# A new order of the steps of a retention layer on VectorE, TensorE and ScalarE

**Profile.** One profiled execution on the slowest core, in us unless ns is written; L12 is line 12 of the kernel. 1 busy time (PEld: TensorE's weight loads), 2 busy tenths in 40 slices (PEclk: granted clock), 3 DMA queues, 4 the chain that ended last, 5 costly groups with the idle time before them and its releaser, 6 DMA issues.

```text
span 985.6 us, 26543 instructions
## 1 busy us (share of the span) xinstructions
PE 835.4 (85%) x8607; PEld 626.8 (64%) x8607; DVE 759.1 (77%) x1935; ACT 667.6 (68%) x1370; POOL 563.2 (57%) x801
## 2 busy tenths in 40 slices
PE   4898899999999778288888787999999999997884
PEld 3565666666657778256666666666666666656883
DVE  4688788888887777367666766688888888978885
ACT  2588788888876577234444444788888888884773
POOL 4135566665746577435555556246757575746676
PEclk9999999999999899689999999799999999998998
DMA  9994796000006576300000000000000000045681
GB/s 278 379 413 62 217 416 263 11 21 11 21 13 184 170 238 191 97 1 2 0 0 0 0 2 1 1 2 13 22 11 21 11 22 11 17 132 179 196 237 56
DMA packets 41812, 96.64 MB, mean 98 GB/s; under 512 B 5224, under 2 KB 25470, under 8 KB 37260
## 3 DMA queue, kind: packets, MB, share of 16 engines
q1 hardware_dynamic: 36236, 83.11, 26.0%
q0 software_dynamic: 5504, 12.63, 3.6%
HBM read 43.64 MB, written 53.13 MB: 98 GB/s over the span
## 4 chain that ended last, share of the span: by engine, by line
PE 41%; DVE 21%; issue 18%; POOL 11%; ACT 3%; DMA 3%; DVEq 2%; SPq 1%; POOLq 0%; ACTq 0%
DVE mx L1357 9%; PE duo L576 8%; PE duo L632 7%; PE duo L569 3%; DVE qk_lo L1346 2%; POOL out L1931 2%; PE duo L641 2%; DVE att_un L1682 2%; PE duo L840 2%; PE duo L570 2%; PE duo L723 2%; PE duo L905 2%; POOL x_mid L1931 2%; PE duo L843 2%; POOL xs L1923 1%
## 5 line engine op out<-in xcount | busy, mean ns | idle before, releaser
L1357 DVE TENSOR_REDUCE mx<-duo 128x4 fp32r<-128x1024 f32 x256 | 312.3, 1220 | 70.2 <-PE duo L576 65.3
L1047 ACT ACTIVATE probs<-duo 128x1024 f32<-128x1024 f32 x256 | 263.1, 1028 | 58.2 <-PE duo L582 55.1
L576 PE MATMUL duo<-stacks 32*128 32x256 f32 x1024 | 133.2, 337 | 35.7 <-DVE mx L1357 30.0
L632 PE MATMUL duo<-probs,v_st 128*32 128x256 f32 x2048 | 142.1, 397 | 0.3
L582 PE MATMUL duo<-q_st,stacks 32*128 32x256 f32 x1024 | 131.4, 335 | 0.1
L576 PEld LDWEIGHTS duo<-stacks 32*128 32x128 f32 x1024 | 80.5, 191 | 71.7 <-issue 41.3
L569 PE MATMUL duo<-qk_hi,sel_r 128*128 128x256 f32 x256 | 83.6, 347 | 8.8 <-DVE qk_lo L1346 8.8
L1827 POOL TENSOR_TENSOR a_ln<-mv_ln,eps_ln 128x2 f32<-128x2 f32 x32 | 6.3, 195 | 146.7 <-DVE mv_ln L1322 146.5
L723 PE MATMUL duo<-w,xs 128*128 x608 | 78.2, 284 | 4.5 <-DVE hidden L1524 1.8
L632 PEld LDWEIGHTS duo<-probs,v_st 128*32 128x32 f32 x2048 | 54.5, 111 | 42.3 <-issue 4.3
L582 PEld LDWEIGHTS duo<-q_st,stacks 32*128 32x128 f32 x1024 | 77.9, 188 | 1.4 <-ACT probs L1047 0.5
(11 more groups left out here) (219 smaller groups left out, 2202.3 us busy)
## 6 DMA issues: line engine op xcount, KB each, us to landing
x_sorted<-ret SPq DMA_DIRECT2D x2, 17476.0 KB, 52.5
wbuf<-w_pack SPq DMA_DIRECT2D x38, 512.0 KB
ret<-x_sorted SPq DMA_DIRECT2D x22, 257.0 KB, 3.4
stacks<-x_sorted SPq DMA_DIRECT2D x12, 257.0 KB, 3.7
wside<-w_pack SPq DMA_DIRECT2D x38, 66.0 KB
w_pack<-wbuf SPq DMA_DIRECT2D x2, 1024.0 KB, 7.6
decay_rows<-prow SPq DMA_DIRECT2D x1, 1536.0 KB
xs<-x_sorted SPq DMA_DIRECT2D x4, 257.0 KB, 3.9
```

The source lines that it names most:

```text
L576: return pe.matmul(score_bank[h % 2][:, t * SEQ:(t + 1) * SEQ], q_st[r:r + 32, g, t * P:(t + 1) * P], k_st[r:r + 32, g, :], start=True, st ...
L632: last = pe.matmul(pv_bank[32 * j:32 * j + 32, cols], v_st[:, t, h, :], probs[:, h % RING, t, :], start=(t == 0), stop=(t == TT - 1))
L1047: act.activation(probs[:, h % RING:h % RING + 2, :, :], duo_now[:].rearrange("p (n t q) -> p n t q", n=2, t=TT), ACT.Exp, scale=SCALE).the ...
L1357: dve.tensor_reduce(rows, score_duo[:].rearrange("p (n t k) -> p n t k", n=2, t=TT), AX.X, ALU.max, negate=True).then_inc(max_done, 1)
```

**Starting point.**

| what | value |
|---|---|
| time, median of 3 runs | 988.34 us (987.29 to 991.01) |
| the profiled execution | 987.68 us |
| its span in the profile | 985.6 us |
| TensorE matmuls busy, whole span | 835.4 us (85%) |
| VectorE busy, whole span | 759.1 us (77%) |
| ScalarE busy, whole span | 667.6 us (68%) |
| GpSimd busy, whole span | 563.2 us (57%) |
| stretch from 408 to 585 us, the retention layer: TensorE / VectorE busy | 146.10 / 117.88 us of 177 |
| the same stretch: ScalarE / GpSimd busy | 71.94 / 88.41 us of 177 |

**Task.**

```python
x = x + 0.5 * ffn(layernorm(x))          # attention, 16 heads, then one of 4 experts per token
x = x + retention(layernorm(x))          # the layer of the change
x = x + 0.5 * ffn(layernorm(x))

def retention(h):                        # per sequence: 256 tokens, 8 heads
    q, k, v = split(h @ W_qkv, [128, 256], axis=-1)
    q, k = rotary(q, sin, cos, scale), rotary(k, sin, cos, 1.0 / scale)
    s = einsum('bhtd,bhsd->bhts', q, k) * 16 ** -0.5 * decay_mask   # causal, one decay per head
    out = einsum('bhts,bhsv->bhtv', s, v)
    normed = group_norm(out)             # each token and head, 32 values
    return (silu(h @ W_g) * normed) @ W_proj
```

**Modification.** The steps in body(i) stand in another order on three engines; GpSimd's order stays. No operation is added or removed, and no buffer changes. On VectorE the rotations of the next sequence come right behind the first two masks, ahead of the residual addition and the sum of squares; the gate comes later, behind the layer norm steps. On TensorE the output projection is done one body later, behind the next projections of queries and keys; gates and values come between the two weighings; the transposes of the weighed values to tokens, which stood behind the queries and keys of the next body, come at the end of the body. On ScalarE the copy of the gated values moves to the end. The steps woven into the third layer are numbered anew.

```diff
 TensorE, body(i):
                         if s == 0 and live(i + 1, 0):
                             queries_keys(i + 1)
-                        elif s == 1 and live(i - 1, 0):
-                            out_to_tokens(i - 1)
+                        elif s == 1 and live(i - 3, 0):
+                            project(i - 3)
                         elif s == 2 and live(i, 0):
                             scores(i, 1)
-                        elif s == 3 and live(i + 1, 0):
+                        elif s == 3 and live(i, 0):
+                            weigh(i, 0)
+                        elif s == 4 and live(i + 1, 0):
                             gates(i + 1)
-                        elif s == 4 and live(i, 0):
-                            weigh(i, 0)
-                        elif s == 5 and live(i, 0):
+                        elif s == 5 and live(i + 1, 0):
+                            values(i + 1)
+                        elif s == 6 and live(i, 0):
                             weigh(i, 1)
-                        elif s == 6 and live(i + 1, 0):
+                        elif s == 7 and live(i + 1, 0):
                             scores(i + 1, 0)
-                        elif s == 7 and live(i - 2, 0):
+                        elif s == 8 and live(i + 2, 0):
+                            to_dims(i + 2)
+                        elif s == 9 and live(i - 2, 0):
                             gated_to_dims(i - 2)
-                        elif s == 8 and live(i + 1, 0):
-                            values(i + 1)
-                        elif s == 9 and live(i + 2, 0):
-                            to_dims(i + 2)
-                        elif s == 10 and live(i - 2, 0):
-                            project(i - 2)
+                        elif s == 10 and live(i, 0):
+                            out_to_tokens(i)
 ScalarE, body(i):
-                        elif s == 4 and live(i - 2, 0):
+                        elif s == 4 and live(i + 1, 0):
+                            out_values(i + 1)
+                        elif s == 5 and live(i + 2, 0):
+                            out_dims(i + 2)
+                        elif s == 6 and live(i - 2, 0):
                             out_gated(i - 2)
-                        elif s == 5 and live(i + 1, 0):
-                            out_values(i + 1)
-                        elif s == 6 and live(i + 2, 0):
-                            out_dims(i + 2)
 VectorE, body(i):
                         if s == 0 and live(i, 0):
                             mask_scores(i, 0)
                             mask_scores(i, 1)
-                        elif s == 1 and live(i - 3, 0):
-                            add_output(i - 3)
-                        elif s == 2 and live(i - 1, 0):
-                            sum_squares(i - 1)
-                        elif s == 3 and live(i + 1, 0):
+                        elif s == 1 and live(i + 1, 0):
                             rotate(i + 1, 0)
                             rotate(i + 1, 1)
+                        elif s == 2 and live(i - 3, 0):
+                            add_output(i - 3)
+                        elif s == 3 and live(i - 1, 0):
+                            sum_squares(i - 1)
                         elif s == 4 and live(i, 0):
                             mask_scores(i, 2)
                             mask_scores(i, 3)
-                        elif s == 5 and live(i + 1, 0):
-                            gate(i + 1)
-                        elif s == 6 and live(i + 2, 0):
+                        elif s == 5 and live(i + 2, 0):
                             normalized(i + 2, 0)
                             normalized(i + 2, 1)
-                        elif s == 7 and live(i + 3, 0):
+                        elif s == 6 and live(i + 3, 0):
                             statistics(i + 3)
-                        elif s == 8 and live(i - 1, 0):
+                        elif s == 7 and live(i + 1, 0):
+                            gate(i + 1)
+                        elif s == 8 and live(i + 3, 0):
+                            aggregate(i + 3)
+                        elif s == 9 and live(i - 1, 0):
                             group_normalized(i - 1)
-                        elif s == 9 and live(i + 3, 0):
-                            aggregate(i + 3)
 TensorE, behind the last body (retain takes steps of body(i), attend those of the third layer):
             retain(BATCH - 1, slots(1, 2))
             attend(BATCH - 1, slots(0, 2))
-            retain(BATCH - 1, slots(4, 4))
-            retain(BATCH - 1, slots(7, 7))
+            retain(BATCH - 1, slots(3, 3))
+            retain(BATCH - 1, slots(9, 9))
             attend(BATCH - 1, slots(3, 5))
-            retain(BATCH - 1, slots(5, 5))
+            retain(BATCH - 1, slots(6, 6))
+            retain(BATCH, slots(1, 1))
             retain(BATCH - 1, slots(10, 10))
-            retain(BATCH, slots(1, 1))
             attend(BATCH - 1, slots(6, 7))
```

More of the change, by code:

```diff
@@ L971, in _ @@
             attend(BATCH - 1, slots(0, 2))
-            retain(BATCH - 1, slots(4, 4))
-            retain(BATCH - 1, slots(7, 7))
+            retain(BATCH - 1, slots(3, 3))
+            retain(BATCH - 1, slots(9, 9))
             attend(BATCH - 1, slots(3, 5))
-            retain(BATCH - 1, slots(5, 5))
+            retain(BATCH - 1, slots(6, 6))
+            retain(BATCH, slots(1, 1))
             retain(BATCH - 1, slots(10, 10))
-            retain(BATCH, slots(1, 1))
             attend(BATCH - 1, slots(6, 7))
             attend(BATCH, slots(0, 0))
-            retain(BATCH, slots(7, 7))
+            retain(BATCH, slots(9, 9))
             attend(BATCH, slots(1, 2))
-            retain(BATCH, slots(10, 10))
+            retain(BATCH + 1, slots(1, 1))
             attend(BATCH, slots(3, 3))
-            retain(BATCH + 1, slots(7, 7))
+            retain(BATCH + 1, slots(9, 9))
             attend(BATCH, slots(4, 4))
-            retain(BATCH + 1, slots(10, 10))
+            retain(BATCH + 2, slots(1, 1))
             attend(BATCH, slots(5, 7))
@@ L1232, in _ @@
             attend(BATCH, slots(0, 0))
-            retain(BATCH, slots(4, 4))
+            retain(BATCH, slots(6, 6))
             attend(BATCH, slots(1, 3))
-            retain(BATCH + 1, slots(4, 4))
+            retain(BATCH + 1, slots(6, 6))
             attend(BATCH, slots(4, 4))
@@ L1771, in _ @@
             attend(BATCH - 2)
-            retain(BATCH - 1, slots(0, 2))
-            retain(BATCH - 1, slots(4, 4))
+            retain(BATCH - 1, slots(0, 4))
             attend(BATCH - 1, slots(0, 4))
-            retain(BATCH - 1, slots(8, 8))
-            retain(BATCH, slots(1, 1))
+            retain(BATCH - 1, slots(9, 9))
+            retain(BATCH, slots(2, 2))
             attend(BATCH - 1, slots(5, 7))
-            retain(BATCH, slots(2, 2))
+            retain(BATCH, slots(3, 3))
             attend(BATCH, slots(0, 1))
-            retain(BATCH, slots(8, 8))
+            retain(BATCH, slots(9, 9))
             attend(BATCH, slots(2, 2))
-            retain(BATCH + 1, slots(1, 1))
+            retain(BATCH + 1, slots(2, 2))
             attend(BATCH, slots(3, 4))
-            retain(BATCH + 2, slots(1, 1))
+            retain(BATCH + 2, slots(2, 2))
             attend(BATCH, slots(5, 7))
```

**After the run.** Faster: a run takes 3.6% less time than it did.

| what | before | after |
|---|---|---|
| time, median | 989.67 us (987.29 to 998.04, 4 runs) | 953.97 us (951.38 to 960.52, 4 runs) |
| ratio to before, 95% interval | | 0.9635 (0.9557 to 0.9713) |
| span of the profiled execution | 985.6 us | 949.3 us |
| its TensorE / VectorE busy | 85% / 77% | 87% / 80% |

The account below looks back on a forecast made before the run. The prediction took a turn across TensorE, ScalarE and VectorE to bound the retention rounds, with no engine full. Cutting 14 rounds from 11.3 to 9.6 us saves 24 us, giving 964 us, between 956 and 976.

Parts of the forecast that it names:

- the change acts in the retention layer alone: Retention layer: one loop round per sequence over three engines; 24 us saved there, all on the path that sets the end.
- a turn through transposes to tokens, square and sum of squares: Retention rounds: TensorE, ScalarE, VectorE in turn, then rotations and second masks; removing the transposes ends TensorE's 1.8 us wait.
- a TensorE that comes later with more done: Retention rounds: TensorE has projection, weighing, gates and values to do while VectorE rotates and masks; no size given.
- the rotations wait for the queries and keys alone: VectorE in the retention rounds: after the change, rotations need only the queries and keys; no separate size given.
- TensorE's own work is 9.4 us a round: Retention rounds: TensorE busy 10.19 of 12.00 us, taken as 9.4 us a round, which the new round should approach.
- the new round 9.6: Retention rounds: each falls from 11.3 us on average to 9.6, near TensorE's own work of 9.4.
- little slack: Loop from second masks through the projections back to them: reason for taking 9.6 us a round, not 9.4.
- The sum: Second sequence's rotation to the last one's: 14 x (11.3 - 9.6) = 24 us saved.
- the tail stays about the same: After the retention rounds: the third layer starts earlier, and the tail's own time stays about the same.
- fuller rounds should spare most of the lower clock: Retention rounds: some lost time to a lower clock, 0.86 in one stretch; fuller rounds should mostly avoid this.
- The strongest way to slower: VectorE stands at the rotations if ScalarE's copies delay projections: 11.8 us a round, 7 us more, 995 us; slower 0.03.

**Why the prediction was right in kind and too small.**

The main cause of the 36 us: TensorE no longer stands still ahead of the second weighing. Before, it had 3.1 us of work between the queries and keys and that weighing and then waited 1.8 us for VectorE's masks; after, it has 4.5 us of work there, the masks are done 0.3 to 0.4 us before it arrives, and it is busy 40.00 of 40 us, from 490 to 530 us, where it was 34.58. A round fell from 11.09 us, and 12.6 to 12.7 in some, to 9.09.

Point by point:

- That the change acts in the retention layer alone, and that all of its gain is on the path that sets the end: right. The stretch from the second to the last rotation became 33.6 us shorter, and the whole kernel 36 us.
- That the loop is closed by a turn through transposes to tokens, square and sum of squares, and that taking the transposes out of it frees the round: half right. With the transposes alone moved in the kernel before, the rounds took 9.65 us and the kernel 963.5 us, 26 us less. But with them alone put back into the kernel after, where VectorE's rotations stay ahead of the sum of squares, the rounds took 9.40 us and the kernel 957.9 us, so most of the gain stays without that move. With the values alone put back behind the second weighing the rounds took 10.10 us, with the projection alone put back 10.23. So there were two ways out of the same wait, masks that come earlier and a TensorE that comes later with more done, and the change takes both. The prediction named the second in half a sentence and gave it no price. What the second is worth with the whole old turn left in place was not tried. Nor do the projection and the values fill this one wait alone: without the values, the chain went through ScalarE's heads of the next sequence, and without the projection in its new place, that step waited for ScalarE's copy.
- That the rotations wait for the queries and keys alone: right, and needed. With VectorE's old order in the kernel after a round took 9.74 us. VectorE's new order alone, in the kernel before, took 10.40.
- That TensorE's own work is 9.4 us a round, and the new round 9.6: this is the step that failed, the term of the sum that was mis-sized. The measured round is 9.09. Of the 0.5 us, about 0.14 was arithmetic: a stretch of 12.00 us with 10.19 busy held one idle gap of 1.8 us, so a round of 11.09 held 11.09 - 1.8 = 9.3 us of work, not 10.19/12.00 of 11.09. Another 0.2 us, the step from 9.3 to 9.09, lies in groups of matmuls that take less time in the new order: the second weighing, no longer behind a stand, 0.79 us instead of 0.86, the first group of the queries and keys 0.87 instead of 0.98. The rest, 0.2 us, was a reserve for a loop with "little slack"; the masks came 0.3 to 0.4 us ahead, and that was enough. The sum also gave 9.6 us to all 14 rounds, when the first three, with the pipeline still filling, took 8.1 to 8.6. The 11 full rounds account for 5.7 us and the first three for 3.9, together the 9.6 us between 24 forecast and 33.6 measured.
- That the tail stays about the same, and nothing on the filling: the profiled execution gained 3.6 us in the filling, where the granted clock was 1.00 instead of 0.66, and lost 5.0 us behind the last rotation, 3.9 of them beside a stretch of 23 us at the lower clock. Neither is shown to come from the order. The stretch ahead of the first rotation, nearly all of it the unchanged first layer, took 412 to 418 us over the profiles of all eight kernels, so some 4 us of a single pair of executions need no cause in the change. These three stretches nearly cancel (2.7 us in all), so the size of the round and of the first rounds is what the forecast missed. The forecast was 964 us, between 956 and 976; the measured 953.97 us lies 2 us below that range.
- That fuller rounds should spare most of the lower clock: right for the rounds. Before, the granted clock was 0.59 from 486 to 490 us, and three rounds with such stretches took 12.60 to 12.71 us, 4.7 us in all over 11.09. It was 1.00 throughout from 440 to 540 us in the kernel after and in all the partial orders, even at 1.0 us of idle time a round. The Trainium skill, in "TensorE: Matmul & The Clock Gate", Part 1, describes a gate with two states in which activity releases the throttle; the trace agrees in the two levels (1.2 GHz, 0.50 granted, and 2.4 GHz, 1.00) and in that, among these kernels, only the one with the 1.8 us wait lost the clock in mid-layer.
- The strongest way to slower, a stand of VectorE at the rotations of 2.4 us a round, a figure that no row gave: the wait exists, but it is 0.8 us a round, VectorE was busy 36.32 of 40 us and TensorE did not feel it.

The Trainium skill, in "Perfetto Trace Analysis", section "Optimizing DMA Performance", says under its strategies that when "the matmul engine is idle waiting for other engines to finish their work", those engines are to be optimised. The runs show a second remedy: no operation was taken out here; earlier masks and other sequences' work for TensorE, both by order alone, took the wait away.

**What to carry to other kernels.**

When the busiest engine waits for another in a software pipeline, count its work between the instruction that feeds the other engine and the one that takes the answer, and set it against the other engine's work in the same gap; steps of other iterations that fit in between can close the gap as a shorter chain does. Then follow each moved step to all that waits for it: five of the six partial orders here had a wait of their own that the whole set has not. Size the new round by the old round less its idle time, not by a busy share of a stretch that is no whole number of rounds, and give the filling rounds a term of their own. Look at the granted clock before a difference between two stretches is put down to the order.

**What was not expected of the hardware.**

The same group of matmuls takes a different time behind other neighbours at the full clock. Two transposes (L912) took 0.37 us right behind the scores (after) and 0.22 behind the values (before); four transposes of the gated values (L898) took 0.59 behind the scores (before) and 0.44 behind other transposes (after); the values took 1.06 behind the scores (after with the values put back) and 0.86 behind the gates (after). So a round of TensorE's work varies by some tenths of a us with the order alone. What makes the difference was not tried by itself.
